# A wait on TensorE's column count in the middle of GpSimd's gather bursts, in a graph network kernel

**Profile.** How to read it: one execution, slowest core, us unless ns; L and a number is a source line. 1 busy time by engine, 2 the same in 40 slices (tenths; PEclk the granted TensorE clock), 3 DMA queues, 4 the chain that set the end, 5 groups by cost and what they waited for, 6 DMA issues and landing times. The chain is left out here.

```text
span 10223.7 us, 105650 instructions
## 1 busy us (share of the span) xinstructions
PE 6608.8 (65%) x29219; PEld 5567.8 (54%) x29219; DVE 7359.8 (72%) x13024; ACT 5582.9 (55%) x6064; POOL 7457.0 (73%) x7352
## 2 busy tenths in 40 slices
PE   6888878859987996996998588721114333343333
PEld 5766667748877885885887477621113122232222
DVE  8777756666775775876677699935554788848887
ACT  2444456657766775775776466523332455535553
POOL 7888867767767776776776777677776777677774
PEclk9998879979998997997999688855555666656665
DMA  6444433322332332332455355434443555545553
GB/s 228 89 80 80 77 87 79 81 66 71 87 83 54 89 87 52 90 85 69 109 147 134 94 138 136 127 94 139 135 131 100 182 188 183 172 133 182 184 191 101
DMA packets 755139, 1183.90 MB, mean 116 GB/s; under 512 B 468839, under 2 KB 529107, under 8 KB 743651
## 3 DMA queue, kind: packets, MB, share of 16 engines
q0 software_dynamic: 322752, 363.08, 18.4%
q1 hardware_dynamic: 368221, 470.65, 14.9%
q10 hardware_dynamic: 64070, 349.10, 8.5%
HBM read 733.35 MB, written 461.77 MB: 117 GB/s over the span
## 5 line engine op out<-in xcount | busy, mean ns | idle before, releaser
L1159 POOL DMA_INDIRECT turned<-d_t,idx x5788 | 5468.2, 945 | 1825.7 <-issue 1751.4
L1304 PE MATMUL banks<-pair,hot 128*128 128x462 f32 x16184 | 3476.4, 375 | 185.9 <-DVE wide L1425 138.5
L1304 PEld LDWEIGHTS banks<-pair,hot 128*128 128x128 f32 x16184 | 3057.7, 190 | 603.7 <-DVE wide L1425 201.8
L1360 PE MATMUL banks<-ident,wide 128*128 128x128 f32 x588 | 161.0, 418 | 1581.6 <-ACT wide L1179 864.2
L922 ACT ACTIVATE hot<-keys,row 128x1024 fp32r<-128x1024 f32 (+1 forms) x1036 | 1073.4, 1117 | 152.5 <-PE banks L1304 73.5
L841 POOL DMA_INDIRECT d_acc<-work,idx x560 | 953.2, 1702 | 226.4 <-issue 165.6
L1635 DVE TENSOR_TENSOR_SCAN wide<-banks,wide 128x224 f32<-128x224 f32 (+4 forms) x1288 | 1037.0, 871 | 5.8
L1360 PEld LDWEIGHTS banks<-ident,wide 128*128 128x128 f32 x588 | 101.8, 210 | 1655.1 <-ACT wide L1179 894.8
L1273 ACT COPY wide<-wide 128x952 f32<-128x952 f32 (+2 forms) x252 | 502.7, 1995 | 841.6 <-DVE wide L1635 841.6
L933 ACT ACTIVATE hot<-hot 128x3584 fp32r<-128x3584 f32 (+1 forms) x296 | 907.7, 3114 | 0.6
L1425 DVE TENSOR_TENSOR wide<-banks,member 128x462 f32<-128x462 f32 x1156 | 670.3, 632 | 287.0 <-PE banks L1304 253.9
(11 more groups left out here) (352 smaller groups left out, 9780.7 us busy)
## 6 DMA issues: line engine op xcount, KB each, us to landing
d_e<-wide ACTq DMA_DIRECT2D x168, 924.0 KB
turned<-d_t,idx POOLq DMA_INDIRECT x5788
d_e<-wide ACTq DMA_DIRECT2D x84, 1008.0 KB
wide<-d_b SPq DMA_DIRECT2D x60, 1344.0 KB
keys<-d_key SPq DMA_DIRECT2D x124, 512.0 KB, 4.1
keys<-d_edge_key SPq DMA_DIRECT2D x29, 1792.0 KB, 7.0
d_b<-wide SPq DMA_DIRECT2D x28, 1344.0 KB
wide<-d_edge SPq DMA_DIRECT2D x84, 448.0 KB, 6.6
```

What stands on the lines that cost most here:

```text
L1159: gp.indirect_dma_start(rows[:, b, k, :], None, table[:, :], offset(idx[:, b, k:k + 1])).then_inc(s["gathered"][b], 16)
L1304: mm = nc.tensor.matmul(ps_cols[i], hot[:, place, i, j, :], flat(g.pair[:, part, j]), start=(j, part) == (0, 0), stop=(j, part) == (SETS - ...
```

**Old kernel.**

- time, median of 3: 10229.64 us
- profiled execution: its time / its span: 10226.52 / 10223.7 us
- TensorE busy (granted clock of the whole span 0.793): 6608.8 us, 65%
- VectorE busy: 7359.8 us, 72%
- ScalarE busy: 5582.9 us, 55%
- GpSimd busy: 7457.0 us, 73%
- gathers, line 1159, of all passes: 5788 records, 5468.2 us busy, mean 945 ns
- VectorE at line 1545 waiting for gathers, first GAT pass (1400 to 2210 us): 28 times, 205.2 us
- the same, second GAT pass (2200 to 3060 us): 22 times, 106.4 us
- the same, third to fifth GAT pass: 20, 20 and 21 times, 95.3, 95.7 and 98.1 us
- the same, dot pass (5500 to 6700 us): 5 times, 36.0 us

**Task.**

```python
def _gat_layer(x, src, dst, W, a_src, a_dst, b, n):
    h = x @ W
    al = h @ a_src
    ar = h @ a_dst
    logit = jax.nn.leaky_relu(al[src] + ar[dst], SLOPE)
    alpha = _segment_softmax(logit, dst, n)
    out = jax.ops.segment_sum(alpha[:, None] * h[src], dst, num_segments=n)
    return out + b
...
# the dot layer
e = jnp.sum(k[src] * q[dst], axis=-1)
e = jax.nn.leaky_relu(e, negative_slope=NEG_SLOPE)
...
out = jax.ops.segment_sum(f[src] * a[:, None], dst, num_segments=N)
```

**Patch.** In the GAT and dot passes, from chunk 2 on, GpSimd stops before gather number KG // 2 of each chunk until TensorE's count of picked columns has reached a value: in GAT passes X // 2 columns of set chunk + AH + 1, in the dot pass one column of set chunk + 1. That set belongs to the same chunk as the gathers. A semaphore increment follows the wait. The passes without picks are as before.

```diff
         def _(gp):
-        def gather(t, b, columns):
+        def wait_for_picks(chunk):
+
+            if dot:
+                gp.wait_ge(picks["cols_done"], X * chunk + 1)
+            else:
+                gp.wait_ge(picks["cols_done"], X * (chunk + AH) + X // 2)
+            gp.sem_inc(s["pool_steps"], 1)
+
+        def gather(t, b, columns, hold=None):
 
             gp.wait_ge(s["rows_used"][b], t + 1)
             gp.wait_ge(s["idx_ready"][b], t + 1)
 
             gp.sem_inc(s["pool_steps"], 1)
             for k in range(columns):
+                if hold is not None and k == hold_at:
+                    hold(2 * t + b)
                 gp.indirect_dma_start(rows[:, b, k, :], None, table[:, :],
                                       offset(idx[:, b, k:k + 1])).then_inc(s["gathered"][b], 16)
 
-        if X:
-            gather(0, 0, KG - X * AH)
-            gather(0, 1, KG)
-        with gp.Fori(1 if X else 0, LOOPS) as t:
+        hold = wait_for_picks if X else None
+        hold_at = KG // 2
+        gather(0, 0, KG - X * AH if X else KG)
+        gather(0, 1, KG)
+        with gp.Fori(1, LOOPS) as t:
             for b in range(2):
-                gather(t, b, KG)
+                gather(t, b, KG, hold)
```

**After the run.** About level: a run takes 0.17% more time than it did.

The changed kernel takes 10244.08 us, median of 39 runs (10239.64 to 10257.16). Beside it the kernel before took 10226.33 us, median of 39 runs (10219.13 to 10237.03). The ratio is 1.0017, with a 95% interval of 1.0012 to 1.0022: slower by 17.75 us, 0.17%. The two profiled executions have spans of 10223.7 and 10241.6 us, 17.9 us apart.

A forecast was written before the change was run, and what follows sets the result against it. The prediction took GpSimd to set the pace of the GAT passes and VectorE that of the dot pass; four stalls of 4.2 us made 17 us, 10229.6 + 17 = 10246.6, predicted as 10247 us, range 10236 to 10266.

The forecast's parts named there:

- Which engine paces, and that a stall is paid in full: GAT passes: GpSimd sets the pace, 321 gathers filling 400 us, so a wait that holds is paid in full.
- Where it stalls and for how long: Chunk 2, before the eleventh gather: GpSimd stands still 3.7 us, about 4.2 us with restart; four passes make 17 us.
- Only one stall a pass: Chunk 3 on: column ready by 2435.82, GpSimd asks about 2438, no stall; TensorE then gains about one microsecond per chunk.
- A satisfied wait is free: Waits on GpSimd: one already satisfied seems free, as the waits between bursts are in the kernel before.
- The first GAT pass: VectorE waited for gathers in all 28 chunks, so TensorE should be ahead throughout: nothing added.
- The dot pass: VectorE sets the pace; a burst at its middle at 6500.1 is held until about 6507.4, disappearing in slack.
- The way to the other side: 140 GAT chunks each some 0.2 us shorter from less crowded transfers: 28 us less against 17 more, near 10219.

**Why the prediction was right.**

**Main cause.** The kernel is 17.75 us slower (ratio 1.0017, 1.0012 to 1.0022) because GpSimd, which sets the pace of the GAT passes, stands still once in each of the four passes whose picks run two sets ahead, for 4.47 us more than its usual gap: 4 x 4.47 = 17.9 us. In each of them its stretch of gathers from chunk 2 on grew from 648.1 to 652.6 us. With the wait left in chunk 2 of these four passes alone, 4 waits instead of 156, the kernel was still 18.2 us slower than before (ratio 1.0016). With no wait at all it was level with before (1.0001).

How near the two figures are is luck: the interval of the ratio allows 12 to 23 us, and between the two traces the four passes grew by 13.7 us and not by 17.9, because their beginnings and ends were 4.2 us shorter in sum; as much came in elsewhere, most of it in passes that have no waits. The cause is shown, its size to a few microseconds only.

**Which engine paces, and that a stall is paid in full.** The prediction took GpSimd as the pacing engine, from 321 gathers in 400 us and from VectorE waiting for gathers in 22 of 28 chunks. Right: those waits rose to 25 and 120.9 us, and the four stretches of gathers grew by just the stalls.

**Where it stalls and for how long.** The prediction put the start of the eleventh gather of chunk 2 beside the moment at which the fourth column of the set was ready, found 3.7 us, and added half a microsecond for the restart. Measured: 3.71 us and 0.76 us. The half microsecond was read from no row, and it was undersized by 0.3 us a pass. A row of before had the time of such a restart: VectorE's weighting that released chunk 2's first gather ended at 2395.33 (line 1615, 3.55 us from 2391.78), and the gather began at 2396.14, 0.81 us later. The position in the burst governs it: with the wait five gathers earlier GpSimd's idle time rose from 4.77 to 11.30 us and the kernel was 49.4 us slower (interval of the ratio 1.0031 to 1.0062), with it five gathers later no stall was left (ratio 1.0002).

**Only one stall a pass.** The prediction held that in chunk 3 the column would be ready before GpSimd asks, and that TensorE would gain from there on. Right: ready at 2434.9, asked at 2437.2, and every later gap between gathers in that pass is the ordinary 0.3 us. The column came 23.5 us after that of chunk 2, and GpSimd needs 25.0 us for a burst: a gain of 1.5 us in this chunk, where the prediction had about one.

**A satisfied wait is free.** Argued before from the gaps between bursts, shown now: with all 156 waits in place, and those of the four passes before gather 16 instead of 11, so that none of these stalled, the ratio was 1.0002 (0.9993 to 1.0011). The four stretches of gathers were about 1 us longer than before, but in that kernel's trace the gathers were 1 to 3 ns slower in every pass, also in those without waits. The interval still allows up to 11 us for the whole kernel; the unchanged gaps of 0.3 us are what speaks against a cost of each wait.

**The first GAT pass.** The prediction took TensorE to be ahead there, because VectorE waited for gathers in all 28 chunks, and forecast no stall. Right: the largest gap that ends with TensorE is 0.3 us, and the stretch of gathers from chunk 2 on is 683.2 us before and after.

**The dot pass.** The prediction let each burst late in the pass be held until the first column of its set was ready, some 7 us, and disappear in slack. The second half is right: GpSimd idled 20.0 us behind TensorE there, yet between GpSimd's indirect writes at the ends of this pass and the one before 1030.6 us went by instead of 1029.2. The size of one wait was wrong. The prediction took a burst of the kernel before, which no earlier wait had delayed. A held burst ends later, so the next one begins later and comes to its own wait later: chunk 24's burst began 724.7 us after the pass's first gather before, and 732.5 us after it now. The idle time of such a wait is 1.5 to 2.0 us, not 7, in every second chunk from chunk 6 on. VectorE's release at the start of a burst, behind which GpSimd had idled 0.6 to 1.8 us in every second chunk from chunk 14 on, now comes in time. In kernels with this wait the stretch was 1027.8 to 1032.0 us, in kernels without it 1026.2 to 1029.6, so a cost of a few microseconds is neither shown nor excluded.

**The way to the other side.** The prediction named a gain of 0.2 us a chunk from less crowded transfers. It did not come: GpSimd sets the time of a chunk, a gather takes 945 ns in both traces, and 321 gathers fill 400 us in both.

**What to carry to other kernels.**

A wait on the engine that sets the pace costs its unsatisfied part and the restart, taken at the one moment at which the other engine is behind; here that was the start of a pass, where TensorE had 36 columns to pick by the time that GpSimd had made 34 gathers, because chunk 0 takes three sets of picks and only four gathers. Put the moment at which the semaphore is reached beside the moment at which the waiting engine comes to it, chunk by chunk from the first one on, and not only in the steady middle. Then ask if the waiting engine has idle time later from which it can recover: GpSimd had none in the GAT passes and its four stretches of gathers grew by 17.9 us in sum; in the dot pass it was not the pacing engine, and between the two traces 20.0 us of waiting moved the end of the pass by 1.4 us.

**What the runs showed of the hardware.**

Two things had not been expected. A wait that GpSimd finds satisfied between two indirect DMAs does not show at all in the gap between them, 0.30 us with or without it, while one that has to be released adds some 0.8 us between the event and the next DMA (0.76 us from the take of VectorE, which waited for the same column, at 2411.46 to the gather at 2412.22; 1.02 us in the kernel with the wait five gathers earlier). And the name behind an idle time is no proof: for the wait of 11.30 us in that kernel the profile names "issue", and for ordinary gaps of 0.30 us, some at gathers that have no wait before them, it names TensorE. What told the waits apart here was the length of the gap and its place.
